# Carries of a segmented softmax scan: PSUM zones written in shifted form, and vector scans that read them where TensorE left them

## Chip, cores and metric

One core of a Trainium2 chip runs the whole program, a stack of four graph layers. The metric is device time in microseconds (us) of one execution. The figure given for a kernel is the median of several runs; beside it stands the time of the one execution that was profiled.

## What is computed

Four graph layers run in turn over 6,250 nodes and 100,000 edges, sorted by destination. The change lies in the first one, a heterogeneous graph transformer with 8 relation types and 8 heads:

```python
att = (q[dst] * key_e).sum(-1) * rel_pri[etype] / sqrt_dk
seg = dst * r + etype
m = jax.ops.segment_max(att, seg, num_segments=s)
ex = jnp.exp(att - m[seg])
den = jax.ops.segment_sum(ex, seg, num_segments=s)
alpha = ex / den[seg]
hmsg = jax.ops.segment_sum(alpha[..., None] * val_e, seg, num_segments=s)
```

So each edge has one score per head, a softmax runs over the edges of each segment (one destination and one relation), and the weighted values are added up for the destination.

## The kernel before

Edges lie in 832 steps of 128 edges. The function `hgt_pass` makes one pass over them. Four steps form a group, and 16 steps (HB) form a block, of which there are 52. For each group GpSimd gathers the rows of keys and values by four indirect DMAs (L970) and builds one-hot matrices with one `tensor_scalar` (L977, tile `hotT`). TensorE expands the queries with them (L1081, `p_q`). VectorE multiplies queries and keys (L1183) and adds up per head (L1189, tile `es`), which gives the scores. Later VectorE scales the values by the softmax weights (L1199), TensorE sums the scaled rows of a step by destination (L1104, `p_sum`) and those of the segment that is open at the end (L1111, `p_u`), and VectorE adds `p_sum` into the accumulator `acc` (L1211).

Between scores and weights stands the softmax chain of the block, the function `chain(p, j)` on TensorE and on VectorE. The 16 x 8 scores of an edge place (128 columns: head h, step s) are transposed, so that a partition is one pair (h, s) and the 128 edges of that step lie along the row (`p_turn`, L1125). A segment runs on along the row and from the end of one row to the start of the next. So each of three quantities takes two scans with a hop between them:

* a scan of each row alone (L1230 for the running maximum, L1245 for the running sum of exponentials, L1258 for the backward pass that gives every edge the log-sum of its segment);
* the ends of the rows (one column, 128 partitions) are turned into a row on partition 0 (L1128; L1134 and L1135; L1141 and L1142, tile `p_small`); one short scan of that row carries them from step to step (L1234, L1250, L1263, tile `crow`); its result is turned back into a column (L1131, L1138, L1145);
* the scan of the rows is done again with that column as initial value (L1238, L1254, L1267).

The short scan needs the ends shifted by one step within each head, and in front of the first step a constant or what the block before left (tile `through`). Before the change VectorE made that shift, by copies from PSUM into tiles `ends`, `fac`, `sums_e` and `endb`, and it also copied each returned column from PSUM into SBUF (`m[:, 0:1]`, `start`).

All engines take their instructions in the order written. `j` runs over the 16 steps of a block. For each `j` TensorE does its part of the chain for block p = b + 1 and then `total` of a step of block b; VectorE does `scale`, `add`, for j below 4 `score` of block p, and then its part of the chain. So the chain of the next block is woven into the sums of the present one. `link(...)` gives an instruction a semaphore that the next VectorE instruction waits for; TensorE and VectorE hand the chain to each other by one semaphore per hop (`s_f1`, `s_e1`, `s_c1`, `s_b1` and so on). `p_sum` has three buffers, so `total` waits for earlier `add`s. GpSimd's `hotT` of a group waits for the expansion two groups back, and its gathers wait for ring places that `total` gives back.

## Time and profile before

| | us |
|---|---|
| median of 3 runs | 8937.27 (8931.68 to 8975.78) |
| profiled execution, its own time | 8929.03 |
| its span in the profile | 8927.2 |
| `hgt_pass`, first to last chain (L1228 starts) | 1381.9 to 3191.8 |

Over the whole span TensorE is busy 74%, VectorE 57%, GpSimd 59% and ScalarE 39%. A row of the profile gives an engine's time in matmuls (PE), weight loads (PEld), vector work (DVE), activations (ACT) and GpSimd (POOL). Line numbers are those of the kernel before; in the changed kernel they are a few lines off. A float32 matmul that isn't a transpose stands in the profile as two MATMUL instructions, a transpose as one.

### The profile page before, as it was taken

The page shows a single profiled execution, that of the slowest core. Times are in us where ns is not written, and L with a number is a line of the kernel's source. Part 1 is how long each engine was busy: PE and PEld are TensorE (multiplying, and loading weights), DVE is VectorE, ACT ScalarE, POOL GpSimd, SP SyncE. Part 2 cuts the span into 40 slices and gives each one's busy share as a digit, 9 for nine tenths or more (in the row PEclk, how much of TensorE's full clock was granted, in tenths as well). Part 3 has the DMA queues.
Part 4 walks back from the last instruction along what each step waited for, and adds up shares of the span by engine and source line. Part 5 has one row for each costly group of instructions (what it writes and reads, how often), then busy time and mean ns, then how long its engine had stood idle before and what let it go on. Part 6 is the DMA issues. An engine that isn't in the chain of part 4 may idle for free. (4 is left out here: it accounts for less than half of the span.)

```text
span 8927.2 us, 118301 instructions
## 1 busy us (share of the span) xinstructions
PE 6565.5 (74%) x26625; PEld 4174.1 (47%) x26625; DVE 5114.0 (57%) x11362; ACT 3478.5 (39%) x8516; POOL 5250.7 (59%) x5176
## 2 busy tenths in 40 slices
PE   1799976888888876477776677774788888855554
PEld 0355543444444445355554555553666663433333
DVE  6322227888888865566666666667555554133334
ACT  0111112333333321355554555552566663333333
POOL 0677746666666610277774577771577770177775
PEclk6899988999999988777777777777899999977777
DMA  0333325555555521455553555553444443333332
GB/s 13 99 121 121 126 106 180 154 148 153 153 152 151 153 79 41 113 151 149 155 151 105 164 150 150 154 152 95 121 130 130 130 121 128 139 104 104 104 104 76
DMA packets 619006, 1123.79 MB, mean 126 GB/s; under 512 B 248839, under 2 KB 365008, under 8 KB 606048
## 3 DMA queue, kind: packets, MB, share of 16 engines
q0 software_dynamic: 251328, 663.04, 26.2%
q1 hardware_dynamic: 353151, 446.27, 15.9%
q10 hardware_dynamic: 14112, 9.64, 0.4%
q8 instruction: 177, 2.90, 0.1%
q14 instruction: 238, 1.94, 0.1%
HBM read 922.45 MB, written 196.02 MB: 125 GB/s over the span
## 5 line engine op out<-in xcount | busy, mean ns | idle before, releaser
L1910 POOL DMA_INDIRECT ga_got<-h_table,src_at x1664 | 1706.2, 1025 | 1188.8 <-POOLq L1785 536.2
L1333 POOL DMA_INDIRECT ag_got<-kr_table,pair_step x832 | 792.6, 953 | 656.6 <-SPq L1310 403.3
L2047 PE MATMUL ga_ps_sum<-ga_got,ga_hot 128*128 128x264 f32 x3328 | 1134.9, 491 | 59.1 <-DVE ga_got L2122 30.8
L970 POOL DMA_INDIRECT hp_got<-kv_table,pair_step x832 | 813.7, 978 | 518.7 <-PE hp_ps_u L1111 209.4
L2659 POOL DMA_INDIRECT ml_got<-p_table,ml_at x832 | 792.9, 953 | 479.0 <-issue 251.5
L1365 PE MATMUL ag_sum<-ag_got,ag_hot 128*128 128x256 f32 x1664 | 597.2, 522 | 461.6 <-DMA ag_got<-kr_table,pair_step 459.4
L483 POOL DMA_INDIRECT sorted_rows<-step_w x782 | 749.4, 958 | 238.8 <-issue 238.8
L2047 PEld LDWEIGHTS ga_ps_sum<-ga_got,ga_hot 128*128 128x128 f32 x3328 | 734.0, 239 | 279.6 <-issue 88.1
L2141 DVE TENSOR_TENSOR acc<-acc,ga_ps_sum 128x264 f32 x1664 | 706.0, 424 | 263.3 <-PE ga_ps_sum L2047 145.0
L1401 DVE TENSOR_TENSOR acc<-acc,ag_sum 128x256 f32 x832 | 350.7, 422 | 690.2 <-PE ag_sum L1365 646.0
L1365 PEld LDWEIGHTS ag_sum<-ag_got,ag_hot 128*128 128x128 f32 x1664 | 411.4, 259 | 647.6 <-issue 401.7
L1104 PE MATMUL hp_ps_sum<-hp_got 128*128 128x257 f32 x1664 | 558.1, 424 | 99.2 <-DVE acc L1211 70.1
L2036 PE MATMUL ga_ps_known<-ga_parts,ga_hotT 128*128 x4992 | 494.0, 176 | 103.2 <-ACT ga_hotT L1945 86.9
L2122 DVE TENSOR_TENSOR ga_got<-ga_got 128x512 f32<-128x512 f32 x832 | 568.4, 683 | 0.0
L2723 PE MATMUL ml_ps_edge<-ml_w,ml_attrT 65*128 65x256 f32 x1664 | 412.2, 391 | 180.7 <-DVE ml_got L2762 179.9
L1081 PE MATMUL hp_ps_q<-hp_q_rows,hp_hotT 128*128 x1664 | 424.9, 400 | 146.5 <-POOL hp_hotT L977 139.3
L700 PE MATMUL ht_p_qkv<-ht_w,ht_xT 128*128 128x256 f32 (+1 forms) x1568 | 529.0, 490 | 0.0
L2036 PEld LDWEIGHTS ga_ps_known<-ga_parts,ga_hotT 128*128 128x128 bf16 x4992 | 388.3, 100 | 298.6 <-issue 186.8
L1982 ACT ACTIVATE ga_apart<-window_iota,place 128x128 f32<-128x128 f32 x1664 | 525.0, 387 | 0.0
L977 POOL TENSOR_SCALAR hp_hotT<-hp_place,part 128x512 f32<-128x512 f32 x208 | 334.2, 1607 | 283.4 <-PE hp_ps_q L1081 264.1
L2762 DVE TENSOR_TENSOR ml_got<-ml_got,ml_ps_edge 128x1024 f32<-128x1024 f32 x208 | 254.1, 1221 | 357.4 <-DMA ml_got<-p_table,ml_at 346.3
L1111 PE MATMUL hp_ps_u<-hp_got,hp_open 128*1 128x256 f32 x1664 | 454.4, 397 | 0.0
(444 smaller groups left out, 12034.4 us busy)
## 6 DMA issues: line engine op xcount, KB each, us to landing
ga_place<-place_ext SPq DMA_DIRECT2D x416, 256.0 KB, 4.1
kv_table<-acc SPq DMA_DIRECT2D x49, 2048.0 KB, 7.3
hp_place<-place_ext SPq DMA_DIRECT2D x208, 256.0 KB, 3.5
kr_table<-rp_p_out SPq DMA_DIRECT2D x49, 1024.0 KB, 3.8
ga_got<-h_table,src_at POOLq DMA_INDIRECT x1664, 2.8
ml_attr<-in_edge_attr SPq DMA_DIRECT2D x832, 32.0 KB
hp_got<-kv_table,pair_step POOLq DMA_INDIRECT x832, 3.7
ml_got<-p_table,ml_at POOLq DMA_INDIRECT x832
```

What stands on the lines that cost most here:

```text
L483: pool.indirect_dma_start(k.sorted_rows, bass.IndirectOffsetOnAxis(ap=k.position[:, j:j + 1], axis=0), k.rows[:, j, :], None).then_inc(s_w ...
L700: mm(o, xT[:, g, c, :], w[:, c, lo:hi], start=(c == 0), stop=False)
L970: pool.indirect_dma_start(got[:, slot(g) + q, 0:2 * D], None, k.kv_table, bass.IndirectOffsetOnAxis(ap=k.pair_step[:, s:s + 1], axis=0))\
L1104: mm(o[:, 0:D + 1], got[:, row, 0:P], got[:, row, D:2 * D + 1], start=True, stop=True).then_inc(s_summed, 1)
L1333: pool.indirect_dma_start(got[:, kk % WAYS, q, 0:table_row], None, table, bass.IndirectOffsetOnAxis(ap=numbers[:, s:s + 1], axis=0)).then_ ...
L1365: nc.tensor.matmul(p_sum[:, g, q, 0:row], hot[:, way, q, :], got[:, way, q, 0:row], start=True, stop=True).then_inc(s_summed, 1)
L1910: pool.indirect_dma_start(got[:, slot(g) + q, :], None, k.h_table, bass.IndirectOffsetOnAxis(ap=k.src_at[:, s:s + 1], axis=0))\
L2036: ins = mm(o, hotT[:, g % 4, q, :], parts[:, ds(windows[q], 1), m, :].squeeze(1), start=(m == 0), stop=(m == 2))
L2047: mm(p_sum[:, q, 0:HROW], hot[:, g % 4, q, :], got[:, slot(g) + q, :], start=True, stop=True)\
L2122: v.tensor_tensor(heads, heads, factor, ALU.mult).then_inc(s_scaled, 1)
L2141: v.tensor_tensor(o, o, p_sum[:, q, 0:HROW], ALU.add).then_inc(s_added, 1)
L2659: pool.indirect_dma_start(got[:, g, q, :], None, k.p_table, bass.IndirectOffsetOnAxis(ap=at[:, g, q:q + 1], axis=0)).then_inc(s_got[g], 16)
```

## The change

TensorE's transposes of the row ends become ordinary matmuls with the identity matrix as moving operand, read without one column per head and written one place further within each head. So the ends arrive shifted, in four zones of `p_small` (LAST, SUM, FACTOR, NEXT), whose remaining places VectorE fills once ahead of the loop. What goes over to the next block is written into the first places of LAST by a matmul of 8 columns. The short scans read the zones in PSUM; FACTOR alone is still copied to SBUF. The returned columns go to free columns of `p_turn`, and the scans take them there as initial value. `m[:, 0:1]` is still copied, but the scan behind no longer waits for it. `through` is copied behind the third short scan in place of ahead of it.

```diff
-        ends = sb("ends", [1, H, HB])
-        fac = sb("fac", [1, H, HB])
-        sums_e = sb("sums_e", [1, H, HB])
-        endb = sb("endb", [1, H, HB])
+        fac = sb("fac", [1, P])
...
+        carried = lambda zone: p_small[0:1, zone * P:(zone + 1) * P]
+        slots = lambda a: a.rearrange("o (h s) -> o h s", s=HB)
+        LAST, SUM, FACTOR, NEXT = range(4)
+        begun = lambda n: p_turn[:, 2 * P + n:2 * P + n + 1]
...
+            early, late = slots(k.ident[:])[:, :, 0:HB - 1], slots(k.ident[:])[:, :, 1:HB]
...
-                    tr(p_small[0:1, 0:P], one[:, P - 1:P], k.ident[:]).then_inc(s_e1, 1)
+                    mm(slots(carried(LAST))[:, :, 1:HB], one[:, P - 1:P], early, start=True, stop=True).then_inc(s_e1, 1)
...
-                    mm(p_small[:, 384:385], crow[:], k.ones[0:1, 0:1], start=True, stop=True).then_inc(s_b1, 1)
+                    mm(begun(0), crow[:], k.ones[0:1, 0:1], start=True, stop=True).then_inc(s_b1, 1)
...
-                    tr(p_small[0:1, P:2 * P], one[:, P - 1:P], k.ident[:])
-                    tr(p_small[0:1, 2 * P:3 * P], xa[:, 2 * P:2 * P + 1], k.ident[:]).then_inc(s_e2, 1)
+                    mm(slots(carried(SUM))[:, :, 1:HB], one[:, P - 1:P], early, start=True, stop=True)
+                    mm(slots(carried(FACTOR))[:, :, 1:HB], xa[:, 2 * P:2 * P + 1], early, start=True, stop=True).then_inc(s_e2, 1)
...
-                    tr(p_small[0:1, 0:P], one[:, 0:1], k.ident[:])
-                    tr(p_small[0:1, P:2 * P], lse[:, P - 1:P], k.ident[:]).then_inc(s_e3, 1)
+                    mm(slots(carried(NEXT))[:, :, 0:HB - 1], one[:, 0:1], late, start=True, stop=True)
+                    mm(slots(carried(LAST))[:, :, 0:1], lse[:, P - 1:P], slots(k.ident[:])[:, :, HB - 1:HB], start=True, stop=True).then_inc(s_e3, 1)
...
-                    v.tensor_copy(ends[:, :, 0:1], through[:, 1 - i, :].unsqueeze(2))
...
-                    link(v.tensor_copy(ends[:, :, 1:HB], row(0)[:, :, 0:HB - 1]))
-                    v.tensor_tensor_scan(crow[:], lows[:, i, 0, :], flat(ends[:]), -BIG, ALU.add, ALU.max).then_inc(s_c1, 1)
+                    v.tensor_tensor_scan(crow[:], lows[:, i, 0, :], carried(LAST), -BIG, ALU.add, ALU.max).then_inc(s_c1, 1)
...
-                    link(v.tensor_copy(m[:, 0:1], p_small[:, 384:385]))
-                    link(v.tensor_tensor_scan(m[:, 1:P + 1], gf, scores, m[:, 0:1], ALU.add, ALU.max))
+                    v.tensor_copy(m[:, 0:1], begun(0))
+                    link(v.tensor_tensor_scan(m[:, 1:P + 1], gf, scores, begun(0), ALU.add, ALU.max))
...
-                    v.tensor_copy(sums_e[:, :, 1:HB], row(P)[:, :, 0:HB - 1])
-                    link(v.tensor_copy(fac[:, :, 1:HB], row(2 * P)[:, :, 0:HB - 1]))
-                    v.tensor_tensor_scan(crow[:], flat(fac[:]), flat(sums_e[:]), 0.0, ALU.mult, ALU.add).then_inc(s_c2, 1)
+                    link(v.tensor_copy(fac[:], carried(FACTOR)))
+                    v.tensor_tensor_scan(crow[:], fac[:], carried(SUM), 0.0, ALU.mult, ALU.add).then_inc(s_c2, 1)
...
-                    link(v.tensor_copy(start[:, 0:1], p_small[:, 385:386]))
-                    v.tensor_tensor_scan(two[:], xa[:, 0:P], xa[:, P:2 * P], start[:, 0:1], ALU.mult, ALU.add).then_inc(s_g2, 1)
+                    v.tensor_tensor_scan(two[:], xa[:, 0:P], xa[:, P:2 * P], begun(1), ALU.mult, ALU.add).then_inc(s_g2, 1)
...
-                    v.tensor_copy(through[:, i, :].unsqueeze(2), row(P)[:, :, HB - 1:HB])
-                    link(v.tensor_copy(endb[:, :, 0:HB - 1], row(0)[:, :, 1:HB]))
-                    v.tensor_tensor_scan(crow[:, ::-1], lows[:, i, 1, ::-1], flat(endb[:])[:, ::-1], -BIG, ALU.add, ALU.max).then_inc(s_c3, 1)
+                    v.tensor_tensor_scan(crow[:, ::-1], lows[:, i, 1, ::-1], carried(NEXT)[:, ::-1], -BIG, ALU.add, ALU.max).then_inc(s_c3, 1)
+                    v.tensor_copy(through[:, i, :].unsqueeze(2), slots(carried(LAST))[:, :, 0:1])
...
-                    link(v.tensor_copy(start[:, 1:2], p_small[:, 386:387]))
-                    link(v.tensor_tensor_scan(two[:, ::-1], gb[:, ::-1], lse[:, ::-1], start[:, 1:2], ALU.add, ALU.max))
+                    link(v.tensor_tensor_scan(two[:, ::-1], gb[:, ::-1], lse[:, ::-1], begun(2), ALU.add, ALU.max))
```

On VectorE the chain of the first block stood like this, from the first scan to the second scan of the sums (a scan is listed as SCALAR_TENSOR_TENSOR):

```order
L1228 COPY hp_ends<-hp_through 1x8
L1230 SCALAR_TENSOR_TENSOR hp_one<-hp_gt,hp_ps_turn 128x128
L1233 COPY hp_ends<-hp_ps_small 1x8x15
L1234 SCALAR_TENSOR_TENSOR hp_crow<-hp_lows,hp_ends 1x128
L1237 COPY hp_m<-hp_ps_small 128x1
L1238 SCALAR_TENSOR_TENSOR hp_m<-hp_gt,hp_m,hp_ps_turn 128x128
...
L1245 SCALAR_TENSOR_TENSOR hp_one<-hp_xa 128x128
L1248 COPY hp_sums_e<-hp_ps_small 1x8x15
L1249 COPY hp_fac<-hp_ps_small 1x8x15
L1250 SCALAR_TENSOR_TENSOR hp_crow<-hp_fac,hp_sums_e 1x128
L1253 COPY hp_start<-hp_ps_small 128x1
L1254 SCALAR_TENSOR_TENSOR hp_two<-hp_xa,hp_start 128x128
```

The same piece of the changed kernel:

```order
L1231 SCALAR_TENSOR_TENSOR hp_one<-hp_gt,hp_ps_turn 128x128
L1234 SCALAR_TENSOR_TENSOR hp_crow<-hp_lows,hp_ps_small 1x128
L1237 COPY hp_m<-hp_ps_turn 128x1
L1238 SCALAR_TENSOR_TENSOR hp_m<-hp_gt,hp_ps_turn 128x128
...
L1245 SCALAR_TENSOR_TENSOR hp_one<-hp_xa 128x128
L1248 COPY hp_fac<-hp_ps_small 1x128
L1249 SCALAR_TENSOR_TENSOR hp_crow<-hp_fac,hp_ps_small 1x128
L1252 SCALAR_TENSOR_TENSOR hp_two<-hp_xa,hp_ps_turn 128x128
```

Four copies are gone in this piece, among them the one that stood ahead of the first scan, and two more further on; no instruction of VectorE outside the chain moved.

On TensorE the chain of the first block stood like this:

```order
L1125 MATMUL hp_ps_turn<-ident,hp_es 128x128
L1128 MATMUL hp_ps_small<-ident,hp_one 1x128
L1131 MATMUL hp_ps_small<-ones,hp_crow 128x1
L1134 MATMUL hp_ps_small<-ident,hp_one 1x128
L1135 MATMUL hp_ps_small<-ident,hp_xa 1x128
L1138 MATMUL hp_ps_small<-ones,hp_crow 128x1
L1141 MATMUL hp_ps_small<-ident,hp_one 1x128
L1142 MATMUL hp_ps_small<-ident,hp_lse 1x128
L1145 MATMUL hp_ps_small<-ones,hp_crow 128x1
L1148 MATMUL hp_ps_turn<-ident,hp_z 128x128
```

and in the changed kernel:

```order
L1127 MATMUL hp_ps_turn<-ident,hp_es 128x128
L1130 MATMUL hp_ps_small<-ident,hp_one 1x8x15
L1133 MATMUL hp_ps_turn<-ones,hp_crow 128x1
L1136 MATMUL hp_ps_small<-ident,hp_one 1x8x15
L1137 MATMUL hp_ps_small<-ident,hp_xa 1x8x15
L1140 MATMUL hp_ps_turn<-ones,hp_crow 128x1
L1143 MATMUL hp_ps_small<-ident,hp_one 1x8x15
L1144 MATMUL hp_ps_small<-ident,hp_lse 1x8
L1147 MATMUL hp_ps_turn<-ones,hp_crow 128x1
L1150 MATMUL hp_ps_turn<-ident,hp_z 128x128
```

Every call stands in its old place; five of them are now matmuls with 8 runs of 15 columns, or with 8 single columns.

## Rows read from the trace of the kernel before

**Rows 1.** Line L1228: min/median/max ns; grouped over 1500 to 3180 us: busy us, mean ns.

```profile
L1228 DVE COPY hp_ends<-hp_through x52: 154/732/1634, 1381.9 to 3191.8; 1x8 f32<-1x8 f32 x52
...
L1228 DVE COPY hp_ends<-hp_through 1x8 f32<-1x8 f32 x47 | 38.7, 824 | 0.0
```

**Rows 2.** Busy time by engine, granted clock, DMA share, in 1500 to 3000 us.

```profile
1500.00:3000.00 1500.00, 1228.85 (x4780) 635.00 (x4781) 1245.20 (x2870) 501.68 (x1269) 930.24 (x843) 0.96 0.53 152
```

**Rows 3.** Timeline of VectorE over one block: start us, us, instruction, idle before it.

```profile
2338.36 0.73 DVE L1228 COPY hp_ends<-hp_through 1x8 f32<-1x8 f32 x1
2339.00 0.40 DVE L1230 TENSOR_TENSOR_SCAN hp_one<-hp_gt,hp_ps_turn 128x128 f32<-128x128 f32 x1
...
2340.07 0.41 DVE L1234 TENSOR_TENSOR_SCAN hp_crow<-hp_lows,hp_ends 1x128 f32<-1x128 f32 x1
...
2342.28 0.16 DVE L1237 COPY hp_m<-hp_ps_small 128x1 f32<-128x1 f32 x1 [0.88 <-PE hp_ps_small L1131]
...
2346.32 0.27 DVE L1248 COPY hp_sums_e<-hp_ps_small 1x120 f32<-1x120 f32 x1
2346.52 0.26 DVE L1249 COPY hp_fac<-hp_ps_small 1x120 f32<-1x120 f32 x1
2346.82 0.58 DVE L1250 TENSOR_TENSOR_SCAN hp_crow<-hp_fac,hp_sums_e 1x128 f32<-1x128 f32 x1
...
2347.87 0.16 DVE L1253 COPY hp_start<-hp_ps_small 128x1 f32<-128x1 f32 x1 [0.15 <-PE hp_ps_small L1138]
2348.06 0.48 DVE L1254 TENSOR_TENSOR_SCAN hp_two<-hp_xa,hp_start 128x128 f32<-128x128 f32 x1
...
2352.32 0.15 DVE L1266 COPY hp_start<-hp_ps_small 128x1 f32<-128x1 f32 x1
2352.51 0.48 DVE L1267 TENSOR_TENSOR_SCAN hp_two<-hp_gt,hp_start,hp_lse 128x128 f32<-128x128 f32 x1
...
2372.87 0.73 DVE L1228 COPY hp_ends<-hp_through 1x8 f32<-1x8 f32 x1
```

**Rows 4.** Timeline of TensorE over the same block.

```profile
2339.46 0.27 PE L1128 MATMUL hp_ps_small<-ident,hp_one 128*1 128x128 f32 x1 [0.54 <-DVE hp_one L1230]
...
2341.87 0.38 PE L1131 MATMUL hp_ps_small<-ones,hp_crow 1*128 1x1 f32 x2
...
2344.32 0.70 PE L1104 MATMUL hp_ps_sum<-hp_got 128*128 128x257 f32 x2 [1.45 <-DVE acc L1211]
2344.95 1.02 PE L1111 MATMUL hp_ps_u<-hp_got,hp_open 128*1 128x256 f32 x4
2345.91 0.27 PE L1134 MATMUL hp_ps_small<-ident,hp_one 128*1 128x128 f32 x1
2346.02 0.27 PE L1135 MATMUL hp_ps_small<-ident,hp_xa 128*1 128x128 f32 x1
...
2347.45 0.38 PE L1138 MATMUL hp_ps_small<-ones,hp_crow 1*128 1x1 f32 x2 [0.73 <-DVE hp_crow L1250]
...
2350.20 0.27 PE L1141 MATMUL hp_ps_small<-ident,hp_one 128*1 128x128 f32 x1 [0.16 <-DVE hp_one L1258]
...
2351.90 0.38 PE L1145 MATMUL hp_ps_small<-ones,hp_crow 1*128 1x1 f32 x2
```

**Rows 5.** GpSimd's tensor_scalar beside L1228: the block above, then a block at 2017 us.

```profile
2338.35 1.59 POOL L977 TENSOR_SCALAR hp_hotT<-hp_place,part 128x512 f32<-128x512 f32 x1
...
2017.18 1.58 POOL L977 TENSOR_SCALAR hp_hotT<-hp_place,part 128x512 f32<-128x512 f32 x1
...
2017.16 1.62 DVE L1228 COPY hp_ends<-hp_through 1x8 f32<-1x8 f32 x1
```

**Rows 6.** VectorE: a block whose L1228 is short, and the next block's L1228.

```profile
2198.66 0.15 DVE L1228 COPY hp_ends<-hp_through 1x8 f32<-1x8 f32 x1
...
2232.59 0.73 DVE L1228 COPY hp_ends<-hp_through 1x8 f32<-1x8 f32 x1
```

**Rows 7.** As rows 2, a stretch inside one block's chain.

```profile
2663.00:2670.00 7.00, 6.69 (x17) 2.65 (x16) 4.94 (x14) 4.71 (x12) 3.41 (x4) 0.52 0.57 150
```

More of the change, by code:

```diff
@@ L913, in hgt_pass @@
         lse = sb("lse", [P, P])
-        start = sb("start", [P, 2])
         w = sb("w", [P, H, HB])
         open_ = sb("open", [P, 2, HB])
-        ends = sb("ends", [1, H, HB])
-        fac = sb("fac", [1, H, HB])
-        sums_e = sb("sums_e", [1, H, HB])
-        endb = sb("endb", [1, H, HB])
+        fac = sb("fac", [1, P])
         crow = sb("crow", [1, P])
@@ L1127, in chain @@
                     pe.wait_ge(s_f1, p + 1)
-                    tr(p_small[0:1, 0:P], one[:, P - 1:P], k.ident[:]).then_inc(s_e1, 1)
+                    mm(slots(carried(LAST))[:, :, 1:HB], one[:, P - 1:P], early, start=True, stop=True).then_inc(s_e1, 1)
                 if j == 6:
                     pe.wait_ge(s_c1, p + 1)
-                    mm(p_small[:, 384:385], crow[:], k.ones[0:1, 0:1], start=True, stop=True).then_inc(s_b1, 1)
+                    mm(begun(0), crow[:], k.ones[0:1, 0:1], start=True, stop=True).then_inc(s_b1, 1)
                 if j == 8:
                     pe.wait_ge(s_g1, p + 1)
-                    tr(p_small[0:1, P:2 * P], one[:, P - 1:P], k.ident[:])
-                    tr(p_small[0:1, 2 * P:3 * P], xa[:, 2 * P:2 * P + 1], k.ident[:]).then_inc(s_e2, 1)
+                    mm(slots(carried(SUM))[:, :, 1:HB], one[:, P - 1:P], early, start=True, stop=True)
+                    mm(slots(carried(FACTOR))[:, :, 1:HB], xa[:, 2 * P:2 * P + 1], early, start=True, stop=True).then_inc(s_e2, 1)
                 if j == 9:
                     pe.wait_ge(s_c2, p + 1)
-                    mm(p_small[:, 385:386], crow[:], k.ones[0:1, 0:1], start=True, stop=True).then_inc(s_b2, 1)
+                    mm(begun(1), crow[:], k.ones[0:1, 0:1], start=True, stop=True).then_inc(s_b2, 1)
                 if j == 11:
                     pe.wait_ge(s_h1, p + 1)
-                    tr(p_small[0:1, 0:P], one[:, 0:1], k.ident[:])
-                    tr(p_small[0:1, P:2 * P], lse[:, P - 1:P], k.ident[:]).then_inc(s_e3, 1)
+                    mm(slots(carried(NEXT))[:, :, 0:HB - 1], one[:, 0:1], late, start=True, stop=True)
+                    mm(slots(carried(LAST))[:, :, 0:1], lse[:, P - 1:P], slots(k.ident[:])[:, :, HB - 1:HB], start=True, stop=True).then_inc(s_e3, 1)
                 if j == 12:
                     pe.wait_ge(s_c3, p + 1)
-                    mm(p_small[:, 386:387], crow[:], k.ones[0:1, 0:1], start=True, stop=True).then_inc(s_b3, 1)
+                    mm(begun(2), crow[:], k.ones[0:1, 0:1], start=True, stop=True).then_inc(s_b3, 1)
                 if j == 13:
@@ L1171, in _ @@
             v.memset(through[:], -BIG)
-            v.memset(endb[:], -BIG)
-            v.memset(fac[:], 0.0)
-            link(v.memset(sums_e[:], 1.0))
+            v.memset(carried(LAST), -BIG)
+            v.memset(carried(FACTOR), 0.0)
+            v.memset(carried(NEXT), -BIG)
+            link(v.memset(carried(SUM), 1.0))
             dve.wait_ge(s_zero, 1)
@@ L1224, in chain @@
                 scores = p_turn[:, 0:P]
-                row = lambda at: p_small[0:1, at:at + P].rearrange("o (h s) -> o h s", s=HB)
                 if j == 4:
                     dve.wait_ge(s_gates[i], 16 * (H + 1) * (p // 2 + 1))
-                    v.tensor_copy(ends[:, :, 0:1], through[:, 1 - i, :].unsqueeze(2))
                     dve.wait_ge(s_turned, p + 1)
```

## The prediction, made before the changed kernel ran

> **What bounds the kernel now.** I read the line table first, to see where the changed lines lie, then the busy time of that stretch, then the timelines of VectorE, TensorE and GpSimd over one block. The change touches one stage, and only its repeated part: 52 blocks between 1381.9 and 3191.8 us [rows 1], which is 1809.9 / 51 = 35.5 us a block. Everything ahead of and behind the stage stays. In the stage TensorE is busy 82% and VectorE 83% [rows 2], so neither is full: they hand the chain to each other and each has work of its own between the hops. What counts is who is waited for at each hop. An ordinary block takes 2372.87 - 2338.36 = 34.51 us [rows 3]. In it the reader is to see three kinds of places:
>
> - VectorE is the one waited for: TensorE idles 0.54 us ahead of L1128, 1.45 ahead of an L1104, 0.73 ahead of L1138 and 0.16 ahead of L1141 [rows 4]. Time taken off VectorE's chain there shortens the block.
> - TensorE is the one waited for: VectorE idles 0.88 ahead of L1237 and 0.15 ahead of L1253 [rows 3]; L1248 starts 0.03 behind the end of L1135 (2346.02 + 0.27), and L1266 starts 0.04 behind the end of L1145 (2351.90 + 0.38) [rows 3, 4]. Between such a hop and the one before, copies taken off VectorE give nothing, and a longer matmul costs.
> - L1228, a copy of 8 elements within SBUF. It takes 0.15 us at best, 0.73 in the median, 1.63 at most, and 0.82 on average [rows 1]. GpSimd's `tensor_scalar` starts within 0.02 us of it [rows 5], and in the long case both end together (2017.18 + 1.58, 2017.16 + 1.62). So this copy stands against GpSimd, and the first scan of the chain is queued behind it: L1230 starts 0.64 us later [rows 3]. The scan itself takes its usual 0.40 us while the same `tensor_scalar` still runs, so it isn't held.
>
> **The change, part by part, for an ordinary block.**
>
> 1. *L1228 goes.* The proof is in the trace: the block at 2198.66 has the short L1228 and takes 2232.59 - 2198.66 = 33.93 us [rows 6], against 34.51, so 0.58 less. That fits TensorE's 0.54 us of idle time ahead of L1128, beyond which it has work of its own. I take 0.57. In the timeline 36 of 52 blocks have the 0.73 us form, 7 the 1.6 us form, which delays the scan by about 0.57 more, 4 the short form, and the other 5 lie between. Sum: 36 x 0.57 + 7 x 1.14 + some 1.4 = 30 us.
> 2. *L1128 becomes a matmul (two instructions).* The trace has no such matmul with runs of 15 columns. The nearest is L1111: one output row, 256 columns, four instructions from 2344.95 to 2345.91, 0.24 us each [rows 4], so 120 columns give 0.11. A transpose of 128 columns takes 0.11 too (L1134 to L1135). So the second instruction adds 0.11 us. From here to L1131 TensorE runs without a break, so this is paid: +0.11. The copy L1233 that goes here is hidden by this TensorE work (VectorE waits 0.88 us ahead of L1237) and gives nothing.
> 3. *L1237 no longer holds its scan.* The linked copies L1253 and L1266 each start 0.19 us ahead of their scans [rows 3]; L1237 is still issued. I take -0.13.
> 4. *L1134 and L1135 become four instructions*, +0.22, on the path (the result is waited for at L1248). L1248 goes: 0.20 to L1249. Together +0.02. L1249 stays, a little wider.
> 5. *L1253 goes:* -0.19. Up to here -0.76.
> 6. *L1141 and L1142 become matmuls.* TensorE is busy from L1138 nearly to L1141, so of the 0.76 it can pass on only what L1138 gained (0.57) and its own 0.16 us of idle time: -0.73. One more instruction of 120 columns and one of 8 give +0.13. The two copies that go here (L1261 ahead of the scan, L1262) are hidden, since L1145 starts only when TensorE has done other sums.
> 7. *L1266 goes:* -0.19. Total -0.79, of which 0.57 is the stall and 0.22 the rest; with the 0.03 to 0.04 us of slack at the hops I take 0.19 for the rest.
>
> Sum: 30 + 52 x 0.19 (10) = 40 us.
>
> Unknown costs. A scan that reads its row or its initial value in PSUM: L1230 reads PSUM and takes 0.40 us, L1234 has both rows in SBUF and takes 0.41 [rows 3], so I take nothing; upper bound 0.1 us each. L1250, with both rows in SBUF, takes 0.58 [rows 3]; with one of them in PSUM it could come down to 0.41, a gain of up to 52 x 0.17 = 9 us, which I don't take. The Trainium skill (VectorE: DVE Perf Modes, "The TRN2 errata") gives an instruction from PSUM a fixed cost of 120 cycles against 58 from SBUF at 0.96 GHz; as an estimate from that page five scans would pay 0.065 us each, 0.32 us a block or 17 us in all, and the sum would be 23 us. The pair L1230 and L1234 disagrees, so the row decides.
>
> *The clock.* In seven microseconds inside one chain the granted clock is 0.52 [rows 7], that is the lower of its two levels, 1.2 GHz, for nearly all of them, behind the stretch in which TensorE idles. Such dips come in about one block of three. The mean block is 35.5 us, the ordinary one 34.51; the difference, 51 x 1.0 = 50 us, less 7 x 0.59 for the long L1228, is what dips cost: 46 us. The change takes idle time from TensorE (0.54 ahead of L1128 goes, some 0.3 of the others, of 2.9 us in these four places), which is over a quarter, though it also shifts every block against what decides the dips. I take a fifth of 46: -9 us, between +10 and -35.
>
> Forecast: 8929.0 - 40 - 9 = 8880 us for an execution like the profiled one. The median of the runs lies 8 us above it, so 8888 us.
>
> **Rivals.**
>
> - *TensorE gives it back* (0.20). Only the stall is gained, and in parts 2 to 7 matmuls cost what copies saved, with the clock unchanged: 8937 - 30 = 8907 us. For it: three of the six hops are TensorE's. Against: the b2 and b3 copies (L1253, L1266) stand behind TensorE and in front of a scan.
> - *The clock recovers far more* (0.20): dips become rare, 8937 - 40 - 33 = 8864 us.
> - *Slower* (0.06): the matmuls that write runs of 15 columns go slowly. Eight instructions of 120 columns stand at e1, e2 and e3, all on the path. Each must take 0.11 + 0.79 / 8 = 0.21 us, nearly twice its estimate, before the gain is gone; at three times (0.33 us) a block gets 8 x 0.22 = 1.76 us longer, 92 us in all, and the time is 8937 - 40 + 92 = 8989. The transpose rows all write one dense row and say nothing on it. The Trainium skill (PSUM — Partial Sum Buffer, "Specifications (TRN2)") says that any access pattern that isn't contiguous slows matmuls significantly; no run here shows it yet. At twice the estimate, a milder form, the time is 8937 - 40 + 46 = 8943 (0.07).
> - *Nothing moves* (0.07): GpSimd's gathers between expansions turn out to bind the block, so the chain's gain becomes a wait ahead of a score: about 8935.
>
> **How the numbers follow.** The forecast case has 0.40 (8875 to 8905 by the unknowns above). About 0.5% (45 us) is what a measurement of this kernel can tell from no change; the forecast, at 49 us, lies just beyond it. Faster by over 0.5% (below 8892.6): two thirds of the forecast case (0.27), the clock rival (0.20): 0.47. Slower by over 0.5%: 0.06. The rest, 0.47, is within. The range of 8 in 10 goes from 8858, the clock rival with L1250's gain, to 8928, short of the two cases of dear writes and of half of the one in which nothing moves.
>
> **What would show it.** An ordinary block of 33.7 us; the first scan of the chain directly behind L1211; TensorE's idle time ahead of the first turned column gone; MATMUL rows of about 0.11 us start to start at e2; short scans at 0.41 us; fewer stretches with a clock near 0.5. Wrong would be: MATMULs with runs of 15 columns at 0.2 us or more, scans with an initial value in PSUM above 0.5 us, blocks that stay at 34.5, or dips in half the blocks.

## The result, and the profile after

| | us |
|---|---|
| before, median | 8936.4 (8931.7 to 8975.8, 4 runs) |
| changed, median | 8862.8 (8860.2 to 8869.5, 4 runs) |
| ratio | 0.9909, 95% interval 0.9881 to 0.9938 |
| profiled execution of the changed kernel, its span | 8867.7 |
| first to last scan of the chain, before and changed | 1809.5 and 1741.1 |

The change makes the kernel faster by 0.9%, 74 us; 49 were forecast. The gain lies in `hgt_pass`: from the first to the last chain 68.4 us are gone. (Of these 59.5 are left at the end of the span, 8927.2 against 8867.7; this was the slowest of the four executions, the others have spans of 8858.4 to 8862.7.)

First the clock and the busy time of the changed kernel, in the columns of [rows 2]:

```profile
1500.00:3000.00 1500.00, 1269.21 (x5185) 666.15 (x5182) 1218.49 (x2722) 521.33 (x1319) 987.92 (x879) 0.98 0.56 158
2270.00:2274.00 4.00, 4.00 (x12) 1.50 (x10) 1.32 (x3) 0.00 (x0) 0.88 (x2) 0.58 0.46 145
```

The mean clock rose from 0.96 to 0.98. A dip is a stretch in which the granted clock stands at its lower level; the second line is one of the changed kernel: four microseconds at or near that level, where [rows 7] show seven. Counted in the traces from the first to the last scan of the chain, the clock stood at the lower level for 171 us in the kernel before and for 79 us in the changed one.

The first scan of the chain, in four blocks in a row (timeline of VectorE, changed kernel):

```profile
2201.91 0.41 DVE L1231 TENSOR_TENSOR_SCAN hp_one<-hp_gt,hp_ps_turn 128x128 f32<-128x128 f32 x1
...
2235.58 0.41 DVE L1231 TENSOR_TENSOR_SCAN hp_one<-hp_gt,hp_ps_turn 128x128 f32<-128x128 f32 x1
...
2269.26 0.41 DVE L1231 TENSOR_TENSOR_SCAN hp_one<-hp_gt,hp_ps_turn 128x128 f32<-128x128 f32 x1
...
2304.29 0.41 DVE L1231 TENSOR_TENSOR_SCAN hp_one<-hp_gt,hp_ps_turn 128x128 f32<-128x128 f32 x1
```

Two blocks of 33.68 us and one of 35.03, the one with the dip. The pattern, two blocks without a dip and one with, holds from 1690 us to the end. In all, 18 of the 51 blocks have a dip; of the kernel before 25 have one, and most of those last longer. The block of [rows 3] took 34.51 us; the forecast for it was 33.7.

The chain on VectorE in the block that starts at 2235.58, to be held against [rows 3]:

```profile
2236.48 0.41 DVE L1234 TENSOR_TENSOR_SCAN hp_crow<-hp_lows,hp_ps_small 1x128 f32<-1x128 f32 x1 [0.17 <-PE hp_ps_small L1130]
...
2238.99 0.16 DVE L1237 COPY hp_m<-hp_ps_turn 128x1 f32<-128x1 f32 x1 [1.19 <-PE hp_ps_turn L1133]
2239.07 0.48 DVE L1238 TENSOR_TENSOR_SCAN hp_m<-hp_gt,hp_ps_turn 128x128 f32<-128x128 f32 x1
...
2243.01 0.28 DVE L1248 COPY hp_fac<-hp_ps_small 1x128 f32<-1x128 f32 x1 [0.27 <-PE hp_ps_small L1137]
2243.32 0.41 DVE L1249 TENSOR_TENSOR_SCAN hp_crow<-hp_fac,hp_ps_small 1x128 f32<-1x128 f32 x1
...
2244.20 0.67 DVE L1252 TENSOR_TENSOR_SCAN hp_two<-hp_xa,hp_ps_turn 128x128 f32<-128x128 f32 x1 [0.16 <-PE hp_ps_turn L1140]
...
2248.87 0.49 DVE L1263 TENSOR_TENSOR_SCAN hp_two<-hp_gt,hp_ps_turn,hp_lse 128x128 f32<-128x128 f32 x1 [0.50 <-PE hp_ps_turn L1147]
```

And on TensorE, to be held against [rows 4]:

```profile
2236.07 0.37 PE L1130 MATMUL hp_ps_small<-ident,hp_one 128*1 128x120 f32 x2
2236.37 0.69 PE L1096 MATMUL hp_ps_sum<-hp_u_less,hp_hot 1*128 1x256 f32 x2
...
2238.58 0.38 PE L1133 MATMUL hp_ps_turn<-ones,hp_crow 1*128 1x1 f32 x2
...
2240.91 0.70 PE L1104 MATMUL hp_ps_sum<-hp_got 128*128 128x257 f32 x2 [1.32 <-DVE acc L1214]
...
2242.40 0.37 PE L1136 MATMUL hp_ps_small<-ident,hp_one 128*1 128x120 f32 x2
2242.61 0.37 PE L1137 MATMUL hp_ps_small<-ident,hp_xa 128*1 128x120 f32 x2
...
2243.79 0.38 PE L1140 MATMUL hp_ps_turn<-ones,hp_crow 1*128 1x1 f32 x2 [0.18 <-DVE hp_crow L1249]
...
2246.54 0.36 PE L1143 MATMUL hp_ps_small<-ident,hp_one 128*1 128x120 f32 x2 [0.16 <-DVE hp_one L1256]
...
2248.46 0.38 PE L1147 MATMUL hp_ps_turn<-ones,hp_crow 1*128 1x1 f32 x2
...
2249.74 0.33 PE L1150 MATMUL hp_ps_turn<-ident,hp_z 128*128 128x128 f32 x1 [0.28 <-DVE hp_z L1264]
...
2269.76 0.37 PE L1130 MATMUL hp_ps_small<-ident,hp_one 128*1 128x120 f32 x2
```

For the last stretches two more rows of the kernel before are needed:

```profile
2353.38 0.33 PE L1148 MATMUL hp_ps_turn<-ident,hp_z 128*128 128x128 f32 x1 [0.47 <-DVE hp_z L1268]
...
2373.97 0.27 PE L1128 MATMUL hp_ps_small<-ident,hp_one 128*1 128x128 f32 x1 [0.54 <-DVE hp_one L1230]
```

The reader is to see that TensorE's 0.54 us of idle time ahead of the first turned column is gone, that the 1.45 became 1.32 and the 0.73 became 0.18, and that VectorE waits longer for TensorE (1.19 for 0.88, and 0.50 ahead of L1263, where nothing was waited for). Start-to-start times between the chain's calls on TensorE give the change hop by hop:

| stretch on TensorE | before | changed | difference | forecast |
|---|---|---|---|---|
| L1128 to L1131 | 2.41 | 2.51 | +0.10 | +0.11 |
| L1131 to the L1104 behind the wait | 2.45 | 2.33 | -0.12 | -0.13 |
| from there to L1138 | 3.13 | 2.88 | -0.25 | +0.02 |
| L1138 to L1141 | 2.75 | 2.75 | 0 | -0.19, of which 0.16 passed on |
| L1141 to L1145 | 1.70 | 1.92 | +0.22 | +0.13 |
| L1145 to L1148 | 1.48 | 1.28 | -0.20 | -0.19 |
| L1148 to the next L1128 | 20.59 | 20.02 | -0.57 | -0.57 |
| block | 34.51 | 33.69 | -0.82 | -0.76 |

(The forecast's parts add up to 0.79; it took 0.76 for the sum.)

### The profile page after: what moved, and what is told of

Same layout as the page of the kernel before. It is cut to its first block and busy times, and to the rows that moved or that the text cites. A ratio compares the mean times of both kernels' runs of the same rounds, so it can differ in the third digit from the quotient of the medians.

```text
span 8867.7 us, 118562 instructions
## 1 busy us (share of the span) xinstructions
PE 6552.5 (74%) x26885; PEld 4182.1 (47%) x26885; DVE 5022.0 (57%) x11051; ACT 3479.3 (39%) x8516; POOL 5281.8 (60%) x5176
## 5 line engine op out<-in xcount | busy, mean ns | idle before, releaser
L970 POOL DMA_INDIRECT hp_got<-kv_table,pair_step x832 | 839.9, 1009 | 449.9 <-issue 195.1
L1104 PE MATMUL hp_ps_sum<-hp_got 128*128 128x257 f32 x1664 | 551.8, 419 | 95.7 <-DVE acc L1214 66.2
L2719 PEld LDWEIGHTS ml_ps_edge<-ml_w,ml_attrT 65*128 65x128 f32 x1664 | 302.2, 191 | 291.4 <-issue 256.6
```

Source lines behind the costliest of these rows:

```text
L970: pool.indirect_dma_start(got[:, slot(g) + q, 0:2 * D], None, k.kv_table, bass.IndirectOffsetOnAxis(ap=k.pair_step[:, s:s + 1], axis=0))\
L1104: mm(o[:, 0:D + 1], got[:, row, 0:P], got[:, row, D:2 * D + 1], start=True, stop=True).then_inc(s_summed, 1)
L2719: ins = nc.tensor.matmul(p_edge[:, q, :], attrT[:, g, q, :], w[:], start=True, stop=True)
```

## The experiments

For each kernel one profiled execution was read in the same way. "Ordinary" is the length of a block without a dip. "Excess" is the time from the first to the last chain beyond 51 such blocks, which is what dips (and, where there is the copy L1228, its long form) cost. From "stall alone" on, each four kernels in a row shared a chip and the runs of the kernel before. Ordinary, mean and excess come from the one profiled execution, the median from all; in "changed + copy back" the profiled execution was 25 us slower than the median, in the others it lies within 11 us of it.

| kernel | ordinary | mean block | excess | median | ratio (95%) |
|---|---|---|---|---|---|
| before | 34.51 | 35.48 | 49.4 | 8936.4 | 1 |
| changed | 33.69 | 34.14 | 23 | 8862.8 | 0.9909 |
| stall alone | 33.87 | 34.47 | 30.8 | 8884.1 | 0.9932 (0.9918 to 0.9945) |
| initial values alone | 34.22 | 36.01 | 91.2 | 8951.5 | 1.0012 (0.9998 to 1.0027) |
| matmuls alone | 35.03 | 36.25 | 62 | 8981.6 | 1.0042 (1.0029 to 1.0055) |
| before + fill | 34.51 | 35.09 | 29.4 | 8915.4 | 0.9968 (0.9956 to 0.9980) |
| changed + copy back | 34.28 | 35.60 | 68 | 8911.4 | 0.9965 (0.9952 to 0.9978) |
| changed + fill, chain | 33.66 | 34.16 | 25.3 | 8860.6 | 0.9911 (0.9897 to 0.9924) |
| changed + fill, expansion | 33.66 | 34.81 | 58.5 | 8901.8 | 0.9958 (0.9943 to 0.9972) |
| changed + both fills | 33.66 | 34.07 | 21.1 | 8860.5 | 0.9912 (0.9899 to 0.9925) |
| changed + small delay | 33.84 | 34.15 | 15.6 | 8866.4 | 0.9914 (0.9895 to 0.9933) |
| changed + middle delay | 34.12 | 34.15 | 1.8 | 8869.2 | 0.9916 (0.9897 to 0.9935) |
| changed + full delay | 34.50 | 35.34 | 42.7 | 8928.5 | 0.9982 (0.9971 to 0.9993) |
| zones alone | 33.97 | 35.00 | 52.4 | 8915.9 | 0.9971 (0.9959 to 0.9982) |
| zones alone + fill | 33.98 | 34.99 | 51.3 | 8906.8 | 0.9906 (0.9889 to 0.9923) |
| stall alone + fill | 33.91 | 34.56 | 33.0 | 8898.0 | 0.9899 (0.9882 to 0.9916) |
| full delay + both fills | 34.51 | 35.12 | 31.2 | 8917.4 | 0.9917 (0.9902 to 0.9933) |
| changed, again | 33.69 | 34.12 | 22.2 | 8871.3 | 0.9869 (0.9852 to 0.9886) |

In these four groups the kernel before had medians of 8943.9, 8941.7, 8944.7 and 8986.5 us; ratios are read within a group. For "matmuls alone" every block has a dip, so its ordinary block is 34.51 plus the difference of the hops outside dips, given below. That the excess is time lost to dips fits the clock in the traces: at the lower level it stood for 293 us with initial values alone, 171 before, 160 with zones alone, 143 with the full delay, 79 in the changed kernel and 24 with the middle delay.

**Where the path gain comes from.** Each part of the change was run alone, and the copy was put back.

Stall alone:

```diff
-                    v.tensor_copy(ends[:, :, 0:1], through[:, 1 - i, :].unsqueeze(2))
...
                     v.tensor_copy(through[:, i, :].unsqueeze(2), row(P)[:, :, HB - 1:HB])
+                    v.tensor_copy(ends[:, :, 0:1], row(P)[:, :, HB - 1:HB])
```

(`ends` is also filled once ahead of the loop.)

> The kernel before, with only the copy of 8 elements ahead of the chain's first scan (L1228) taken out. The first places of the shifted row are filled at the end of the third hop from PSUM instead, behind the copy of through; everything else as before. Theory A (three sources: stall, hops, clock): the stall alone is worth 0.57 us in an ordinary block and 1.1 where it was long, so an ordinary block takes 33.9 to 34.0 us and the kernel gains 30 us, plus what the clock gives or takes (up to 25). Theory B (the stall is the whole gain, the other edits cancel out): an ordinary block of 33.7 us and a gain of 70 to 75 us, as with the whole change. Theory C (the clock is the whole of what was not forecast and comes from the transposes becoming matmuls): a gain of 30 us, dips as many and as long as before.

The chain's first scan in two blocks in a row, with the instruction ahead of it (timeline of VectorE, stall alone):

```profile
1894.31 0.41 DVE L1212 TENSOR_TENSOR acc<-acc,hp_ps_sum 128x257 f32 x1
1894.64 0.41 DVE L1230 TENSOR_TENSOR_SCAN hp_one<-hp_gt,hp_ps_turn 128x128 f32<-128x128 f32 x1
...
1928.18 0.41 DVE L1212 TENSOR_TENSOR acc<-acc,hp_ps_sum 128x257 f32 x1
1928.51 0.41 DVE L1230 TENSOR_TENSOR_SCAN hp_one<-hp_gt,hp_ps_turn 128x128 f32<-128x128 f32 x1
```

A copy that does the same work out of PSUM, at another place, holds nobody. The block is 33.87 us, 0.64 less than before: theory A's mechanism at a little more than its price. The price taken, 0.57, was the difference between the usual and the short form of L1228; with the copy gone, all of the 0.64 us between its start and the scan's [rows 3] goes. Theory B, that the stall is the whole gain, falls on the block (33.69 was its figure), though 60 of the 74 us are gained.

Changed + copy back, the same test from the other side:

```diff
                     dve.wait_ge(s_gates[i], 16 * (H + 1) * (p // 2 + 1))
+                    v.tensor_copy(ends[:, :, 0:1], through[:, 1 - i, :].unsqueeze(2))
```

> The changed kernel, with one copy of 8 elements from SBUF to SBUF (through into an unused tile) put back where L1228 stood, ahead of the chain's first scan. Theory A: the stall is back, 0.57 us in an ordinary block (34.25 us) and 1.6 us copies in some; 30 us of the 74 are lost, and more if the dips grow back to their length of before (up to 25). Theory B: all 74 us are lost. If GpSimd has nothing to do with it, the copy costs 0.08 us, 4 us in all.

VectorE of that kernel at the head of a chain:

```profile
1973.94 0.73 DVE L1231 COPY hp_ends<-hp_through 1x8 f32<-1x8 f32 x1
1974.60 0.40 DVE L1233 TENSOR_TENSOR_SCAN hp_one<-hp_gt,hp_ps_turn 128x128 f32<-128x128 f32 x1
```

and GpSimd at the same time:

```profile
1973.96 1.58 POOL L978 TENSOR_SCALAR hp_hotT<-hp_place,part 128x512 f32<-128x512 f32 x1
```

The stall is back with its 0.73 us row beside GpSimd's `tensor_scalar`, though nothing reads the copy. A block is 0.59 us longer, 30 us in 51 blocks; the excess grew by 45 us as well in this execution, the slowest of the six. By the medians the copy costs 49 to 51 us. The Trainium skill (SBUF — State Buffer, "SBUF: two separate sides") says that VectorE's two-port copies from SBUF to SBUF and GpSimd's instructions lock each other out for a whole instruction. The trace agrees with that in the long form of the copy, which ends with the `tensor_scalar` [rows 5]. The 0.73 us form, 36 of the 52, ends before it, and there the measurement decides.

Initial values alone, in the kernel before:

```diff
-                    link(v.tensor_copy(start[:, 0:1], p_small[:, 385:386]))
-                    v.tensor_tensor_scan(two[:], xa[:, 0:P], xa[:, P:2 * P], start[:, 0:1], ALU.mult, ALU.add).then_inc(s_g2, 1)
+                    v.tensor_tensor_scan(two[:], xa[:, 0:P], xa[:, P:2 * P], p_small[:, 385:386], ALU.mult, ALU.add).then_inc(s_g2, 1)
```

(and the same for the first and the third return)

> The kernel before, with only the return hops changed: the second scans take their initial value in PSUM, in the columns of p_small where it lay before, and m's first column is copied without the scan waiting for it. Theory A: 0.13 + 0.19 + 0.19 us less in a block, an ordinary block of 34.0 us and a gain of 26 us, plus or minus the clock. Theory B: the hops are hidden, a gain of 0 to 5 us. If a scan with its initial value in PSUM is slower than with one in SBUF (0.67 us stands in the profile of the changed kernel for one of the three, against 0.48), the gain is 16 us or less.

The block fell by 0.29 us, a bit over half of the 0.51 expected. Hop by hop the copies were worth what was forecast: 0.13 up to the waited-for L1104, 0.21 from L1138 to L1141, 0.19 behind L1145. But from L1134 to L1138, where nothing was changed, the hop grew by 0.23 us: the short scan L1250 took 0.81 us instead of 0.57. Its rows, with GpSimd's `tensor_scalar` beside it:

```profile
1903.66 0.81 DVE L1250 TENSOR_TENSOR_SCAN hp_crow<-hp_fac,hp_sums_e 1x128 f32<-1x128 f32 x1
1904.14 1.70 POOL L977 TENSOR_SCALAR hp_hotT<-hp_place,part 128x512 f32<-128x512 f32 x1
```

In the kernel before, first the `tensor_scalar` that starts during the L1250 of [rows 3], 0.24 us behind its start, then an L1250 with none beside it:

```profile
2347.06 1.71 POOL L977 TENSOR_SCALAR hp_hotT<-hp_place,part 128x512 f32<-128x512 f32 x1
...
2455.68 0.41 DVE L1250 TENSOR_TENSOR_SCAN hp_crow<-hp_fac,hp_sums_e 1x128 f32<-1x128 f32 x1
```

So this scan of two rows in SBUF takes 0.41 us by itself. Where the `tensor_scalar` starts during it, it ends 0.31 to 0.34 us behind that start: it takes 0.57 us in the kernel before and 0.81 here, where it starts 0.24 us earlier against GpSimd. It looks like the stall of L1228 in another place, and the changed kernel has it too, in the row-wide scan L1252:

```profile
2243.89 1.59 POOL L977 TENSOR_SCALAR hp_hotT<-hp_place,part 128x512 f32<-128x512 f32 x1
...
2278.84 1.59 POOL L977 TENSOR_SCALAR hp_hotT<-hp_place,part 128x512 f32<-128x512 f32 x1
...
2279.44 0.49 DVE L1252 TENSOR_TENSOR_SCAN hp_two<-hp_xa,hp_ps_turn 128x128 f32<-128x128 f32 x1 [0.16 <-PE hp_ps_turn L1140]
```

The first `tensor_scalar` starts 0.31 us ahead of the L1252 shown further up (0.67 us), the second 0.60 us ahead of its L1252. In 35 blocks the lead is 0.30 to 0.33 us and the scan takes 0.66 to 0.68; in the 16 in which it is 0.56 us or more, or none is beside it, the scan takes 0.48 to 0.49. (In the one block left, the second, it starts during the scan, which takes 1.04.) No such lengthening shows in the short scan that reads one of its rows in PSUM: L1249 of the changed kernel takes 0.41 us in all 52 blocks, though in 14 of them a `tensor_scalar` starts during it. That GpSimd is the cause is read from this timing; no run moved the `tensor_scalar`.

And yet the kernel with initial values alone is no faster: the excess nearly doubled, to 91 us, and the mean clock between 1500 and 3000 us is the lowest of all. Its line:

```profile
1500.00:3000.00 1500.00, 1249.70 (x4707) 640.77 (x4707) 1212.98 (x2743) 494.80 (x1252) 945.07 (x831) 0.92 0.53 149
```

That was the first sign that a shorter path doesn't by itself mean fewer dips.

Matmuls alone, in the kernel before (and so for the other four):

```diff
-                    tr(p_small[0:1, 0:P], one[:, P - 1:P], k.ident[:]).then_inc(s_e1, 1)
+                    mm(p_small[0:1, 0:P], one[:, P - 1:P], k.ident[:], start=True, stop=True).then_inc(s_e1, 1)
```

> The kernel before, with the five transposes of row ends made ordinary matmuls with the identity, of 128 dense columns and unshifted, so VectorE's work is untouched. Theory A: five more instructions of 0.11 us, all on the path: an ordinary block of 34.51 + 0.55 - up to 0.16 = 34.9 to 35.1 us, 20 to 29 us slower, plus or minus the clock. Theory C (ordinary matmuls keep the clock up where transposes do not): dips fall in number or length by a third or more, so that the kernel is 10 us slower at most or even faster.

Outside dips the hops L1128 to L1131 and L1134 to L1138 grew by 0.11 and 0.09 us, L1104 to L1134 fell by 0.09, and L1141 to L1145 grew by 0.41, 0.52 in all. So the matmuls' price was forecast rightly in sum. Theory C asked for fewer dips, and here every block has one; as the block is longer as well, the better test is the full delay below: ordinary matmuls, a block as long as before, and still 36 dips and 43 us of excess. Theory C falls. The dense matmuls here (0.31 us from L1128 to L1096, 128 columns) cost as much as those of the changed kernel that write runs of 15 (0.30 us, 120 columns). The Trainium skill (PSUM — Partial Sum Buffer, "Specifications (TRN2)") says that access patterns that aren't contiguous slow matmuls significantly; these rows disagree, and the measurement decides.

Zones alone: the changed kernel with the three linked copies of returned columns put back.

```diff
-                    v.tensor_tensor_scan(two[:], xa[:, 0:P], xa[:, P:2 * P], begun(1), ALU.mult, ALU.add).then_inc(s_g2, 1)
+                    link(v.tensor_copy(start[:, 0:1], begun(1)))
+                    v.tensor_tensor_scan(two[:], xa[:, 0:P], xa[:, P:2 * P], start[:, 0:1], ALU.mult, ALU.add).then_inc(s_g2, 1)
```

> The changed kernel, with the linked copies of the three returned columns put back (m's first column and start), so that only the stall and the shifted zones are left. Theory A: 0.13 + 0.19 + 0.19 us more in a block if the prediction's terms hold, 0.3 if the run with initial values alone is the measure: an ordinary block of 34.0 to 34.2 us and a time of 8878 to 8890 us. If the zones alone were worth nothing beside the stall, the block would be 33.9, as in the run with the stall alone.

The block is 33.97 us, so direct initial values are worth 0.28 us here, as they were alone (0.29), and the zones, beside the stall, cost 0.10 (33.87 without them). The block's gain is thus -0.64 for the stall, +0.10 for the zones and -0.28 for the initial values, -0.82 in all. The median is 8916 where 8878 to 8890 was expected; again the excess, 52 us, makes the difference.

**The clock.** Idle matmuls were put where TensorE waits, to hold its clock: a first set (two matmuls of 256 columns, "fill, chain") and a second one ahead of an expansion, where TensorE then waits for GpSimd's `hotT` (five of 128 columns, "fill, expansion"). "Before + fill" has the first set alone.

```diff
+                    if j == 7 and b >= 0 and p < HBLOCKS:
+                        for _ in range(2):
+                            mm(p_q[:, 0, 0, :], k.ident[:], k.window_iota[:, 0:2, :].rearrange("p q n -> p (q n)"), start=True, stop=True)
                     n = b * HB + j + 2
...
+                    if j == 2 and b >= 0 and g < groups:
+                        for _ in range(5):
+                            mm(p_turn[:, 384:512], k.ident[:], k.window_iota[:, 0, :], start=True, stop=True)
                     if g < groups:
```

> The kernel before, with two idle matmuls (128 rows, 128 stationary columns, 256 moving columns, result unused, into the free bank of the query expansion) added in each block ahead of the sums at j = 7, where TensorE waits 1.45 us for VectorE. They fit into that wait, so an ordinary block stays at 34.5 us. Theory A (dips of the clock are set off by that wait and cost 46 us in all): the dips in the chain go, a gain of 30 to 46 us, unless they turn up elsewhere. Rival (dips have nothing to do with the wait): no change, or 10 us slower where the added matmuls delay the chain.

The kernel before gains 0.3% (28 us) at an unchanged ordinary block, by work that nobody uses. The dips 6 us into the chain are gone. Behind the first two blocks there are still 28 dips, and 22 of them now start 29 to 31 us behind the chain's first scan, around the wait for GpSimd: they moved, and were shorter there (133 us at the lower level in all, for 171).

> The changed kernel with the two idle matmuls of the run on the kernel before, ahead of the sums at j = 7, where TensorE waits 1.32 us. Its dips no longer lie there but behind the wait for GpSimd's one-hot matrices (2.16 us). So under theory A this changes nothing (within 5 us), or costs a little where the matmuls reach beyond the wait.

> The changed kernel with five idle matmuls of 128 columns ahead of the fourth expansion of each block, where TensorE waits 2.16 us for GpSimd (result unused, into free columns of p_turn). Theory A (this wait sets off the 16 dips that are left, 1.34 us each): a gain of 15 to 22 us over the changed kernel, so some 95 us against the kernel before, unless the dips move into the chain. Rival (the dips do not depend on this wait): no gain, block pattern 33.69, 33.69, 35.03 as before.

> The changed kernel with both sets of idle matmuls. Theory A: no dips left between the first and the last chain, every block 33.7 us, a gain of 22 us over the changed kernel. Where the added matmuls reach beyond the waits, up to 0.3 us a block (15 us) is lost again.

On the changed kernel the first set does nothing, as expected. The second was expected to take the dips away and made the kernel 41 us slower: dips of some 10 us or more came up in eleven blocks. With both sets the time is the changed kernel's. Filling the waits isn't a dependable cure.

Then the length of the block alone was varied, with unused copies on the path of the changed kernel:

```diff
                     dve.wait_ge(s_b3, p + 1)
+                    link(v.tensor_copy(spare[:, 0:264], p_small[0:1, 0:264]))
```

> The changed kernel with one linked copy of 8 elements from PSUM into an unused tile ahead of the last scan of the chain, on its path: some 0.2 us more in every block (ordinary block 33.9 us instead of 33.69). Theory A (what the clock costs adds to the path): 10 us slower than the changed kernel, 8873 us. Theory D (dips answer to the length of the block, and eat what the path gains): less than 5 us slower, since a block that is longer by so little has fewer or shorter dips.

> The same with a copy of 264 elements, some 0.45 us more in every block (ordinary block 34.1 us). Theory A: 23 us slower than the changed kernel, 8886 us. Theory D: the three blocks of the changed kernel's pattern (33.69, 33.69, 35.03) have a mean of 34.14; with an ordinary block of 34.14 the dips could go altogether and the time stays near 8863 us; five or more microseconds of added work in TensorE's and VectorE's path for nothing.

> The same with copies of 264 and of 180 elements, some 0.8 us more in every block, so that an ordinary block is as long as that of the kernel before (34.5 us), with no stall at the chain's head and with the changed kernel's matmuls. If the dips answer to the block's length alone, they cost 40 us or more between the first and the last chain as in the kernel before, and the time is 8930 us or above. If they answer to the stall or to which matmuls are run, they stay at 23 us and the time is 8863 + 42 = 8905 us.

Here are the first and last start of the chain's first scan, in one view of each kernel by its line. Changed kernel:

```profile
L1231 DVE TENSOR_TENSOR_SCAN hp_one<-hp_gt,hp_ps_turn x52: 405/407/420, 1382.6 to 3123.8; 128x128 f32<-128x128 f32 x52
```

Small, middle and full delay, in this order:

```profile
L1232 DVE TENSOR_TENSOR_SCAN hp_one<-hp_gt,hp_ps_turn x52: 405/406/420, 1385.2 to 3126.6; 128x128 f32<-128x128 f32 x52
```

```profile
L1232 DVE TENSOR_TENSOR_SCAN hp_one<-hp_gt,hp_ps_turn x52: 405/407/421, 1383.8 to 3125.7; 128x128 f32<-128x128 f32 x52
```

```profile
L1232 DVE TENSOR_TENSOR_SCAN hp_one<-hp_gt,hp_ps_turn x52: 404/407/420, 1382.6 to 3184.8; 128x128 f32<-128x128 f32 x52
```

1741.1, 1741.4 and 1741.9 us for ordinary blocks of 33.69, 33.84 and 34.12: adding 0.15 or 0.43 us to each of 51 blocks costs nothing that can be seen here; the medians are 4 and 6 us above the changed kernel's of another group, where 8 and 22 us were added. The clock explains it. Busy time and clock of the middle delay:

```profile
1500.00:3000.00 1500.00, 1248.02 (x5189) 658.75 (x5188) 1239.71 (x2770) 522.36 (x1319) 991.24 (x880) 1.00 0.56 158
```

It has no dip at all behind its first blocks, and its granted clock is 1.00, the higher level throughout. What the copies add, the dips give back. With the full delay, at the block length of the kernel before and with neither the stall nor transposes, there are 36 dips, the excess is 42.7 us, near the 49.4 of before, and the median is 8928. So theory D holds along this line: on one and the same program, copies that do nothing but lengthen the block move what dips cost from 23 to 1.8 and to 43 us. They stand at one place, ahead of the chain's last scan; a delay elsewhere wasn't run, so length isn't told apart from where the idle time falls.

It doesn't hold across kernels: zones alone (33.97 us) has 52 us of excess between two delayed kernels that have 16 and 2. Whether TensorE's wait in the chain (1.45 us there, 1.32 in the changed kernel) is what sets them apart was tested last:

> The run with zones alone (linked copies of the returned columns put back), plus two idle matmuls ahead of the sums at j = 7, where TensorE waits 1.45 us. Ordinary block as there, 33.97 us. If the wait inside the chain sets off those dips (theory E: both length and waits), the dips 5 to 6 us behind the chain's first scan go, the mean block falls from 35.0 to 34.2 and the time from 8916 to some 8875 us. If the length of the block alone decides (theory D), it stays at 8916.

> The run with the stall alone removed, plus the same two idle matmuls. Ordinary block 33.87 us as there. Theory E: the mean block falls from 34.47 to 34.15 us, the time from 8884 to 8865 to 8870 us. Theory D: no change.

> The changed kernel with 0.8 us of copies in every block (ordinary 34.5), plus idle matmuls in the chain's wait and in the wait for GpSimd. In the run without them dips lie 29 to 31 us behind the chain's first scan, at the wait for GpSimd. Theory E: they go, 8928 falls to some 8905 us. Theory D: no change.

> The changed kernel once more, unaltered, as the measure for the runs of this call: 8863 us, ratio 0.991, within 8 us from run to run where the kernel before spreads over 50.

Against the changed kernel on the same chip (8871.3), zones + fill is 35 us slower, stall + fill 27, full delay + fills 46. Without fills they lay 53, 21 and 66 us above the changed kernel's 8862.8, in other groups. In the profile of zones + fill the dips 5 to 6 us into the chain are gone and more than there were lie 30 us behind its first scan; the mean block is 34.99 for 35.00. With stall alone the excess is 33.0 for 30.8. The full delay gained some of what theory E expected, 42.7 to 31.2 us of excess with fewer but longer dips, now at the chain's head. Theory E in the form that a filled wait removes dips falls: they move. The last run also shows who is steady: the kernel before had its median at 8936 to 8945 us in the first result and three groups and at 8986 in this one, the changed kernel 8863 and 8871. So the gain was 74 us in the first set of runs and 115 in the last; why the kernel before was slower there isn't known.

## Why the prediction was right or wrong

- **Right: who bounds the block, and the stall.** The copy L1228 against GpSimd costs 0.57 us by the row, 0.64 with the copy taken out alone and 0.59 with it put back. One reading was off at the same price: in the long form the scan L1230 still starts 0.65 us behind the copy, but takes 0.97 us for 0.40 (at 2017.82 us in the second block of [rows 5]).
- **Right in sum, and partly by luck: the path.** An ordinary block was forecast at 33.75 and measured at 33.69; 51 x 0.82 = 42 us, where 40 were forecast. The hops from the waited-for L1104 to L1138 gave 0.25 us where +0.02 was forecast. Of this 0.10 lies ahead of L1134, as in "matmuls alone", and 0.17 is L1250's scan, which fell from 0.58 to 0.41 us: the gain named as possible and not taken. The prediction laid its 0.58 to two rows in SBUF; by itself such a scan takes 0.41, and the rest comes with GpSimd's `tensor_scalar` beside it. The two extra matmuls cost their 0.22. The hop to L1141 gave nothing where 0.16 to 0.19 was forecast: the copy went, but the scan behind it, L1252, now meets a `tensor_scalar` and takes 0.67 us for 0.48. Both misses go back, by the timing, to GpSimd, which the prediction looked for at L1228 alone; that they nearly cancel is luck.
- **Wrong: the size of the clock's term.** The step is "I take a fifth of 46: -9 us". Excess fell from 49.4 to 23 us. Of these 26 us some 4 are the long copies, which the forecast has within the stall; but it also has about as much the other way there, for the blocks with a short copy. So 22 to 26 us are the dips' share, two and a half to three times what was taken. The step reasoned from TensorE's idle time: so much less idle, so many fewer dips. That link fails: initial values alone have less idle time than the kernel before and 91 us of excess; filling 1 us of a wait left the changed kernel where it was in one place and cost 41 us in the other; and a delay, which adds idle time, took the dips away altogether. What the runs show in its place is that the cost of dips goes up and down with the block's length and layout, by far more than 9 us. That the term at least had the right sign is luck as well.
- **The chances were split at the wrong place.** The clock rival (8864 us) came nearest, with 0.20; 0.47 on "within 0.5%" leaned on the small clock term.
- **The rivals.** "TensorE gives it back" held for the zones (+0.10 us a block) and not for the initial values (-0.28). Slow writes in runs of 15 columns: excluded by 0.30 us against 0.31 for dense ones. "Nothing moves" by GpSimd: no; TensorE waits 2.16 us for `hotT` as before, and the block shortened nevertheless.

What stays open: what places the dips, within a block and from block to block, why they are short in the changed kernel (1.35 us of cost each, for about 2.2 before), and why zones alone and the delayed kernels differ.

## What to carry to other kernels

A tiny copy within SBUF at the head of a chain can take ten times its own duration when GpSimd starts beside it (L1228: 154 ns at the least, 1634 at the most); copies out of PSUM don't (L1248 and L1249 take 262 to 272 and 259 to 261 ns in all 52 blocks, 21 of them beside a `tensor_scalar`). A scan of rows in SBUF was lengthened in the same way, so a gain in front of it can be lost again where the scan now meets GpSimd: look at what runs beside an instruction that takes longer than usual. Where two engines take turns, count start-to-start times between the hops on the engine that is waited for. Where the clock dips in some blocks, split the time into ordinary blocks and excess before you credit a change with it: here 26 of the 68 us are excess, the last 0.43 us a block of path gain bring nothing, and a neutral delay tells this cheaply.

## What the runs showed of the hardware

- Two idle matmuls a block in the chain's wait gained 28 us for the kernel before (8915 for 8944); five in the expansion cost the changed kernel 41 us (8902 against 8861 for its group's kernel with the chain filled).
- A short scan with both rows in SBUF took 411 to 595 ns (L1250, median 568): 411 or 412 ns without a GpSimd `tensor_scalar` beside it, 499 to 582 where one started during it (29 blocks), 439 to 595 where one had started up to 0.53 us before (8 blocks), and 411 to 413 where it had started earlier. With one row in PSUM it took 407 to 408 in all 52 blocks (L1249 of the changed kernel). Beside a gather (L970) and no `tensor_scalar` such a scan can grow too, but by less: L1263 of the kernel before took 411 to 495 ns.
- The row-wide scan L1252, with its initial value in PSUM, took 668 ns in the median, against 484 with it in SBUF (L1254 before); in the run with initial values alone the same scan took 489. So it isn't the place of the initial value but the `tensor_scalar` that had started 0.3 us before: lengthened scans of both kinds, where the `tensor_scalar` came first, end 0.97 to 0.99 us behind its start. That it is the cause is read from the timing alone.
- The `tensor_scalar` takes 1.58 to 1.59 us, and 1.70 to 1.72 where it starts during such a scan.
